# Interleaving the weight-splitting jobs with the q/k projection, and naming their waits at each load

## What was changed

Three things change. The 16 splitting jobs of each of tiles 2 to 7 are issued one after each q/k block, behind the evacuation of that block, in place of all 16 after the output projection. A load of split halves no longer waits for every store counted so far on the two store semaphores: in tiles 1 to 7 it waits for the stores of tile 0 (`sw_att`), and in the feed-forward part for all stores of the attention part (`sw_ffn_l`). The job's buffer index `pj` has the same parity as `pi` had.

```diff
         def load_w(buf, sl, wsem, fp32_src, scratch_blk, first, reuse_tok,
+                   sw_toks=None):
...
             else:
-                W("sync", reuse_tok,
-                  bd.tok("SW0") if bd.cnt["SW0"] else None,
-                  bd.tok("SW1") if bd.cnt["SW1"] else None)
+                W("sync", reuse_tok, *(sw_toks or ()))
...
+        sw_att = [None]
...
             for oc in range(16):
                 sl = oc % 4
                 dw = load_w(wb, sl, "W%d" % sl, wqk[oc], sqk[oc], a == 0,
-                            t_wb_prev[sl])
+                            t_wb_prev[sl], sw_att[0])
...
                 last["pmm%d" % (sl % 2)] = e2
                 t_evac_qk = e2
+                if a >= 2:
+                    pj = 16 * (a - 2) + oc
+                    presplit(presplit_jobs[pj][0], presplit_jobs[pj][1], pj)
                 if oc in (7, 15):
...
             last["q_sr"] = bd.tok("T")
-            if a >= 2:
-                for pi, (srcw, dstw) in enumerate(
-                        presplit_jobs[16 * (a - 2):16 * (a - 1)]):
-                    presplit(srcw, dstw, pi)
+            if a == 0:
+                sw_att[0] = (bd.tok("SW0"), bd.tok("SW1"))
...
         t_acc_done = bd.tok("V")
+        sw_ffn_l = [(bd.tok("SW0"), bd.tok("SW1"))]
```

More of the change, by code:

```diff
@@ L210, in build_nc, with load_w @@
         t_spl_scrw = [None, None]
-        def load_w(buf, sl, wsem, fp32_src, scratch_blk, first, reuse_tok):
+        def load_w(buf, sl, wsem, fp32_src, scratch_blk, first, reuse_tok,
+                   sw_toks=None):
             if first:
@@ L383, in build_nc @@
                 dwv = load_w(wvb, sl, "WV%d" % sl, wv[kc], sv[kc], a == 0,
-                             t_wv_prev[sl])
+                             t_wv_prev[sl], sw_att[0])
                 W("tensor", dwv)
@@ L574, in build_nc @@
                 dwp = load_w(wbig, sl, "B%d" % sl, wproj[oc], sproj[oc], a == 0,
-                             t_wbig_prev[sl])
+                             t_wbig_prev[sl], sw_att[0])
                 W("tensor", dwp, t_omq_ev if oc == 0 else None, last["pmm%d" % (sl % 2)])
@@ L777, in build_nc @@
                     dws = load_w(wb, sl, "W%d" % sl, wsup[ic], ssup[ic], False,
-                                 t_wb_prev[sl])
+                                 t_wb_prev[sl], sw_ffn_l[0])
                     W("tensor", dws, last["pmm%d" % (sl % 2)])
@@ L810, in build_nc @@
                     dwd = load_w(wbig, sl, "B%d" % sl, wsdown[oc, ih],
-                                 ssdn[oc, ih], False, t_wbig_prev[sl])
+                                 ssdn[oc, ih], False, t_wbig_prev[sl], sw_ffn_l[0])
                     W("tensor", dwd, t_sh_ev, last["pmm%d" % (sl % 2)])
@@ L863, in build_nc @@
                         dwu = load_w(wb, sl, "W%d" % sl, wup[e, ic], sup_s[e, ic],
-                                     False, t_wb_prev[sl])
+                                     False, t_wb_prev[sl], sw_ffn_l[0])
                         W("tensor", dwu, last["pmm%d" % (sl % 2)])
@@ L905, in build_nc @@
                     dwd = load_w(wbig, sl, "B%d" % sl, wdown[oc, ep],
-                                 sdn_s[oc, ep], False, t_wbig_prev[sl])
+                                 sdn_s[oc, ep], False, t_wbig_prev[sl], sw_ffn_l[0])
                     W("tensor", dwd, last["pmm%d" % (sl % 2)])
```

## The program it belongs to

```python
xn = _layernorm(x, axis=-1)
qkv = xn @ w_qkv.T                      # 1024 -> 3072
attn = softmax(einsum('bnhd,bngd->bnhg', q, k) * scale)
o = einsum('bnhg,bngd->bnhd', attn, v)  # 16 x 16 per token
att = swapaxes(o, 1, 2).reshape(b, n, d) @ w_proj.T + b_proj
r = maximum(einsum('th,eih->tei', xn, up_weights), 0)
routed = einsum('tei,ehi,te->th', r * r, down_weights, cw)
sh = maximum(xn @ shared_up_weight.T, 0)
out = x + att + routed + sh * sh @ shared_down_weight.T
```

## The kernel as it stood

| | before |
|---|---|
| median of 3 runs | 4539.53 us (4442.13 to 4713.26) |
| the profiled execution | 4434.89 us |
| its span on the slowest core | 4433.3 us (cores from 4389.6) |
| TensorE matmul busy | 3269.3 us, 74% |
| VectorE, ScalarE busy | 1023.7 us, 581.6 us |
| DMA moved | 506.89 MB, mean 114 GB/s |
| SyncE waiting for the subtractions of the splitting jobs | 359.2 us in 84 waits |

### Profiler output for the unedited kernel

One profiled execution on the slowest core, in us unless ns is written; L12 is line 12 of the kernel. 1 busy time (PEld: TensorE's weight loads), 2 busy tenths in 40 slices (PEclk: granted clock), 3 DMA queues, 4 the chain that ended last, 5 costly groups with the idle time before them and its releaser, 6 DMA issues.

```text
span 4433.3 us, 47096 instructions; the slowest of 8 cores (4389.6 to 4433.3 us)
## 1 busy us (share of the span) xinstructions
PE 3269.3 (74%) x16388; PEld 1807.0 (41%) x16592; DVE 1023.7 (23%) x2190; ACT 581.6 (13%) x1190; POOL 166.4 (4%) x292
## 2 busy tenths in 40 slices
PE   4666772744727265462899997999979999899998
PEld 2455561533615144351344443444434444444443
DVE  2211122121111212114222223122241222322222
ACT  1211011110111111012111011011111001111000
POOL 1001000101010010100000000000000000000000
PEclk8767766867766686775999998999979999899999
DMA  5424325545262553726222223322232232322222
GB/s 146 133 89 130 111 71 191 142 141 167 71 212 73 180 151 99 198 70 205 78 94 81 95 91 110 110 89 92 81 128 76 95 105 92 109 95 76 95 105 95
DMA packets 158292, 506.89 MB, mean 114 GB/s; under 512 B 36056, under 2 KB 36184, under 8 KB 158048
## 3 DMA queue, kind: packets, MB, share of 16 engines
q1 hardware_dynamic: 113520, 411.49, 29.1%
q0 software_dynamic: 27136, 88.16, 6.0%
q10 hardware_dynamic: 17408, 4.20, 0.9%
HBM read 411.44 MB, written 75.50 MB: 110 GB/s over the span
## 4 chain that ended last, share of the span: by engine, by line
PE 66%; DMA 15%; DVE 6%; issue 5%; ACT 4%; ACTq 2%; DVEq 0%; SPq 0%; POOL 0%; POOLq 0%
PE p L278 57%; PE p L521 3%; PE p L503 3%; DMA AR<-sv 2%; ACTq L418 2%; DMA AR<-AR 2%; DMA sdn_s<-AR 2%; DMA sup_s<-AR 2%; DMA wbig<-sproj 2%; DVE AR L256 1%; DMA ssup<-AR 1%; ACT AR L252 1%; PE p L858 1%; ACT AR L514 1%; DMA ssdn<-AR 1%
## 5 line engine op out<-in xcount | busy, mean ns | idle before, releaser
L278 PE MATMUL p<-AR,wb 128*128 128x512 bf16 (+1 forms) x7584 | 1435.6, 353 | 310.7 <-DVE AR L463 103.9
L278 PE MATMUL p<-AR,wbig 128*128 128x512 bf16 (+1 forms) x6052 | 1208.4, 360 | 101.8 <-DMA wbig<-sproj 39.1
L278 PEld LDWEIGHTS p<-AR,wb 128*128 128x128 bf16 x7680 | 784.1, 103 | 974.9 <-issue 401.7
L278 PEld LDWEIGHTS p<-AR,wbig 128*128 128x128 bf16 x6144 | 612.5, 100 | 695.2 <-issue 130.2
L278 PE MATMUL p<-AR 128*128 128x512 bf16 x752 | 193.2, 413 | 432.8 <-issue 379.4
L278 PEld LDWEIGHTS p<-AR 128*128 128x128 bf16 x768 | 77.0, 104 | 546.9 <-issue 481.2
L884 ACT ACTIVATE AR<-AR 128x512 f32<-128x512 f32 x128 | 80.5, 629 | 1190.0 <-DVE AR L879 1190.0
L920 DVE TENSOR_TENSOR AR<-p,AR 128x512 f32<-128x512 f32 x128 | 88.5, 692 | 528.5 <-PE p L278 510.9
L521 PE MATMUL p<-AR 128*128 128x65 f32 x512 | 124.2, 422 | 78.5 <-ACT AR L514 78.5
L256 DVE TENSOR_TENSOR AR<-AR 128x1024 bf16<-128x1024 f32 x96 | 117.1, 1224 | 280.6 <-ACT AR L252 280.5
L879 DVE TENSOR_SCALAR AR<-p 128x512 f32<-128x512 f32 x128 | 88.5, 692 | 345.2 <-PE p L278 345.2
(11 more groups left out here) (90 smaller groups left out, 1232.1 us busy)
## 6 DMA issues: line engine op xcount, KB each, us to landing
wb<-sup_s SPq DMA_DIRECT2D x128, 512.0 KB, 4.2
wbig<-sdn_s SPq DMA_DIRECT2D x128, 512.0 KB, 3.7
wb<-sqk SPq DMA_DIRECT2D x112, 512.0 KB, 5.6
wb<-ssup SPq DMA_DIRECT2D x64, 512.0 KB, 4.6
wbig<-ssdn SPq DMA_DIRECT2D x64, 512.0 KB, 3.6
AR<-sv SPq DMA_DIRECT2D x56, 512.0 KB, 4.0
wbig<-sproj SPq DMA_DIRECT2D x56, 512.0 KB, 4.1
AR<-wup SPq DMA_DIRECT2D x32, 512.0 KB, 5.2
```

The lines of the kernel that those rows point to most:

```text
L278: E.matmul(psum_ap, wa, xa_, start=(first_flag and i == 0), stop=(stop_flag and i == 2)),
```

## Timing with the edit

The edit saved 4.4% of the run time.

The changed kernel takes 4245.99 us (median of 10 runs) against 4442.77 us before (median of 10). The ratio is 0.9555, with a 95% interval of 0.9539 to 0.9572: 4.4% faster, 197 us. In some executions the cores of one die or both show a lower granted clock and the time is some per cent longer; the ratio and the experiments' times leave these out, and no ratio is given where too few others remain.

The account below looks back on a forecast made before the run. It took the splitting jobs, bound by latency, to idle TensorE at the end of tiles 2 to 7. 71 - 41 - 4 = 26 us a tile, six tiles 156, plus some 10, from 4434.89 leaves about 4270 us (4160 to 4390).

Parts of the forecast that it names:

- The forecast for a tile: Tiles 2 to 7: 71 us gained at the tile's end, less 41 in the q/k stage and 4 for odd heads, 26.
- The change removes this block, six times some 71 us.: End of tiles 2 to 7: the splitting jobs' stretch with TensorE idle goes, six times some 71 us, or 426 us.
- A block takes near 6 us, 41 us more in the q/k stage, and 4 us for the move of odd heads.: q/k stage: sixteen blocks of 6 us take 96 us, 41 more; the odd heads' move queues behind a store, about 4 more.
- The 55 us that it set out from: q/k stage before the change: taken as about 55 of the 59 us shown, at a DMA share of 0.44.
- A store of 8 us beside loads: q/k stage: loads slow a job's store to some 8 us, in the sum that makes a block near 6 us.
- two store buffers set the pace: q/k stage: a block's copy waits for the store two blocks back, (8 + 1.05 + 1.24 + 1.5) / 2, near 6 us.
- A full share would be about 327 GB/s, so at least 4.8 us a block.: q/k stage: 219 GB/s at share 0.67 means about 327 at full share, so 1.57 MB take at least 4.8 us.
- Earlier loads behind the last tile, some 10 us.: Behind the last tile: loads come earlier and gain some 10 us, beside the 156 us of six tiles.
- The rival,: q/k stage: loads and stores delay each other, 184 us, 129 more, kernel near 4800; chance 0.06 for slower by over 2%.

## Afterwards

### Why the prediction was right, and where its terms were off

Predicted were 4270 us (4160 to 4390), measured 4245.99 us: the direction was right, and 165 us less were forecast where 197 came.

**The main cause.** The 16 splitting jobs of a tile, which had held TensorE idle for some 78 us at the end of each of five tiles, run beside the q/k products and cost only about 42 us there. The stretch from the output projection to the next v product falls from 104.3 to 28.5 us, and the q/k stage grows from 74.7 to 116.5 us (means over tiles 2 to 6, 8 cores). It takes both parts of the change. With the jobs moved and the old waits kept, the kernel took 5066.56 us: each q/k load then waits for the store of the job ahead of it, and a block is one chain of 16.5 us. With the new waits and the jobs left in place it took 0.9919 of the time before, 36 us less.

**The forecast for a tile.** It was 71 us gained at the tile's end, less 41 in the q/k stage and 4 for the move of odd heads: 26 us. Measured were 75.8 at the tile's end, less 41.8 in the q/k stage, plus 1.6 gained in the v stage, which the forecast left out: 35.6 us.

**"The change removes this block, six times some 71 us."** Right in kind, a little short. The gap of TensorE ran on past the last job to the first v product, 77.9 us in all, because the first v load was held behind the last store (it was issued at 1549.91, took 4.69 us to land, and the product came at 1555.65). The stretch lost 75.8 us in a tile.

**"A block takes near 6 us, 41 us more in the q/k stage, and 4 us for the move of odd heads."** The sum was right, 41.8 us against 45, but partly by luck. The 55 us that it set out from are a stretch that holds 14 of the stage's 16 blocks, and leaves out the wait ahead of them; the whole stage took 74.7 us. And afterwards the sixteen blocks took 116.5 us, 7.3 each and not 6. Both figures were some 20 us too low, and their difference came out.

The reasons given were only part of it. A store of 8 us beside loads was right (8.19 and 8.65 us in the chain). But if two store buffers set the pace, four were expected to win 16 to 24 us a tile; they won 6.3. Cutting each job's load to a quarter on top of four buffers won 8.9 more, and issuing the q/k loads two blocks earlier on top of four buffers won 1.4. The DMA that moves the odd heads of q to the partitions of the even ones landed 15.6 us after the eighth q/k product where it had taken 9.4 (means over tiles 2 to 6, 8 cores), but TensorE's wait behind it grew only from 5.2 to 5.7 us, and not by 4.

**What the sum left out.** It has no wait of TensorE for late q/k halves and no slower clock. Of the 41.8 us more, 26.4 are waits for q/k halves, which had cost nothing before; 12.7 are slower products and 5.8 a longer end of the stage, and waits for evacuations fell by 3.1 (the same means). The products are slower by TensorE's clock: in one stretch, with gaps of 2 to 6 us between blocks, its granted clock was 0.73 in place of 0.85, many blocks of 24 matmuls took 4.1 to 5.3 us in place of 2.78, and the same 352 matmuls were busy 58.30 us against 45.07. How much a faster clock would give back, beside the waits, no run shows. The Trainium skill's page "TensorE: Matmul & The Clock Gate", section "What's actually happening", has two levels, 1.2 and 2.4 GHz; the ratio of 5.29 to 2.78 us for the same 24 matmuls agrees, 1.9.

**"A full share would be about 327 GB/s, so at least 4.8 us a block."** The rate was scaled up from 219 GB/s at a DMA share of 0.67, and the floor was too high. Slices of 2.6 us in the new q/k stretch moved 418 and 424 GB/s. As a mean the stretch reached 240 GB/s at a share of 0.74, so its transfers come in bursts and it was not bound by rate alone. Loads and stores took longer side by side: a 512 KB store took 2.91 us where no other transfer of its core ran and 7.9 us (median) beside loads, and a q/k load 3.5 us before and 7.6 us after. The Trainium skill's page "DMA: Bandwidth & Descriptors", section "Issuing engines are not separate DMA queues", says that transfers of all issuing engines interleave on the same 16 DMA engines; these numbers agree.

**"Earlier loads behind the last tile, some 10 us."** Wrong. The last tile, which was to gain 36 us in all, gained 21.0 where the others gained 35.6. The residual input's loads stand on SyncE behind the last output projection load, and the 9.10 us to their landing are as exposed as the 9.78 us had been. Its q/k stage, which has no next tile to prepare, also grew by more, 48.5 us. The whole forecast of 165 us was thus too low in five tiles and too high in the sixth.

**The rival,** that loads and stores delay each other to 11.5 us a block and the kernel ends near 4800 us, did not come: the stage of 116.5 us is 7.3 us a block. Only with the old waits kept was it that slow, at 16.5 us a block, and there by a chain of waits and not by transfers that delay each other: the store took 2.91 us.

**What stays open.** With four store buffers and quarter loads the q/k stage is still 101.3 us against 74.7 without jobs: 19.5 us of waits for q/k halves, 9.1 of slower products and 3.7 at its end, less 5.7 of waits for evacuations. Whether the halves come late by the rate of the DMA engines, by the stores' bytes or by the order of issue, no run parts, since with the loads issued earlier other waits took their place.

### What to carry to other kernels

Work that is bound by latency and not by an engine can be moved beside another stage, but it isn't free there: here it had cost 76 us a tile and still cost 42. A wait that means "all stores so far" must first be narrowed to the stores it needs, or the moved work and the stage become one chain (820 us here: 5066.56 against 4245.99). And when a wait is removed, look for the one behind it: with the q/k loads issued two blocks ahead their wait fell by 18.3 us and the stage by 1.4, because evacuations, held behind other work on ScalarE, VectorE and GpSimd, took its place.

### What the runs showed of the hardware that I had not expected

A 512 KB store issued by GpSimd landed in 2.91 us with no other transfer of its core under way, where I had put 5 to 6 us for it, and took 7.9 us beside the loads of its own core. In slices of 2.6 us one core moved up to 424 GB/s while all eight were running the same program, though the mean of the stretch was 240. With the q/k loads issued ahead, ScalarE took 21.29 us to issue 16 small DMAs (10.94 us in the stage shown without that edit), and TensorE waited 20.58 us behind them.
